# First attention of a fused four-layer block as one list of units, the threshold search behind it unrolled, and the second half of the first mixture layer as a pipeline

### What does this kernel compute?

```python
x = x + L0_xattn(ctx, layernorm(x), ...)   # 8 heads of 64; keys = norm(ctx) and gated latents: 77 + 512
x = x + L0_ffn(layernorm(x), ...)          # router, softmax, top 2 of 8, then the 256 best of 512 rows per expert
x = x + L1_xattn(layernorm(x), ctx, ...)   # 16 heads of 8
...
# L0_ffn
gate_scores = softmax(x @ w_gate_w + w_gate_b)
masked = gate_scores * top2_mask
route = masked / (masked.sum(axis=0) + EPS) * capacity      # sum over the batch: all four are needed
_, seq_ids = top_k(route.transpose(2, 0, 1), 256)           # per expert and batch
h = gelu(xg @ W1 + b1); o = h @ W2 + b2                     # of the rows taken, added back to their places
```

### What does the change do?

The first attention becomes one list of 160 units. The opening, with the maxima of batch 0, takes in the double norm of batch 1, the latent values and the first keys of batch 0. In each batch the 32 maxima of the next one stand in units 2 to 33; the copies of the keys for the maxima go from ScalarE to VectorE; latent values are made in units 13 to 25; transposes and projection of a batch go into its own later units and the first units of the next, as do its residual, the norm for the mixture layer (units 10 to 30) and its router and ranking (units 31 to 38). Only the last batch's norm and router are left in the mixture layer. Several tiles get a second buffer.

```diff
+            pe_first0(pe)
+            pe_scores0(pe, 0, 0)
+            pe_scores0(pe, 0, 1)
+            for b in range(B):
+                more = b < B - 1
+                for n in range(UNITS0):
+                    if n % 5 == 0 and n < 35:
+                        pe_keys0(pe, b, n // 5 + 1)
+                    elif n == 35 and more:
+                        pe_keys0(pe, b + 1, 0)
+                    if n < 38:
+                        pe_scores0(pe, b, n + 2)
+                    elif more:
+                        pe_scores0(pe, b + 1, n - 38)
+                    if b and n in (1, 2, 3):
+                        if n == 3:
+                            pe_turn0(pe, b - 1, 3)
+                        pe_project0(pe, b - 1, n - 1)
+                    if b and n == 5:
+                        pe_project0(pe, b - 1, 3)
+                    if more and n in KEYS_MAX:
+                        pe_keys_max(pe, b + 1, KEYS_MAX[n])
...
+                    if b and n == 29:
+                        pe_norm0(pe, norm_of(1, b - 1))
+                    if b and n == 31:
+                        pe_router0(pe, b - 1)
+                    if more and n == 35:
+                        pe_shift(pe, s, b + 1)
+                    if more and 0 <= n - MAX_FROM < STEPS0:
+                        pe_max0(pe, b + 1, n - MAX_FROM)
...
+                    pe_values0(pe, b, n)
```

VectorE's part of it, in the order of one unit:

```diff
+                    if more and 0 <= n - MAX_FROM < STEPS0:
+                        dve_max0(dve, b + 1, n - MAX_FROM)
+                    if more and n in KEYS_MAX:
+                        dve_keys_max(dve, b + 1, KEYS_MAX[n])
...
+                    if mA and n == 3:
+                        dve_scale(dve, mA)
+                        dve_stats(dve, mA, True)
+                    if mA and n == 7:
+                        dve_scale(dve, mA, True)
...
+                    if mB and n == 12:
+                        dve_scale(dve, mB)
...
+                    if b and n == 32:
+                        dve_chain0_shift(dve, b - 1)
+                    if b and n == 36:
+                        dve_chain0_scores(dve, b - 1)
+                    if b and n == 38:
+                        dve_chain0_rank(dve, b - 1)
```

```diff
-            with dve.Fori(0, 32 // UNROLL) as i:
-                for j in range(UNROLL):
-                    n = (i * UNROLL + j) * 4
...
+            for i in range(BITS):
+                n = 4 * i
```

```diff
-            with pe.Fori(0, B) as b:
...
-                pe_keep_clock(pe, 9)
...
-                pe_keep_clock(pe, 4)
-                pe.wait_ge(done, s["first"] + b + 1)
+            spread(0)
+            spread(1)
+            for b in range(B):
+                down(b)
+                if b < B - 2:
+                    spread(b + 2)
+                if b == 1:
+                    pe_norm(pe, norm_of(2, 0))
...
+            hidden_kept(0)
+            hidden_kept(1)
+            residual(0)
+            dve_stats(dve, norm_of(2, 0))
+            hidden_kept(2)
+            dve_scale(dve, norm_of(2, 0))
+            residual(1)
+            hidden_kept(3)
+            residual(2)
+            residual(3)
...
                         pe.wait_ge(m1["chain"], 7)
-                        pe_keep_clock(pe, 20)
```

More of the change, by code:

```diff
@@ L198, in build @@
         c0 = sems("c_", "seq xh xl neg")
-        m1 = sems("m_", "in_ cp sd chain up us pr bq bqf mm md")
+        m1 = sems("m_", "in_ mz cp sd chain up us pr bq bqf mm md")
         block = ctx.enter_context(nc.Block())
@@ L405, in pe_prep @@
                 nc.tensor.matmul(bank(7, KA), prod, ones8, start=False, stop=True).then_inc(m1["bq"], 1)
-        STEPS2 = {2 * k + 1: k for k in range(24)}
-        _free = [9 * b + u for b in range(B) for u in range(9) if not (b == 0 and u < 3 or u == 8 and b < B - 1)]
+        STEPS2 = {2 * k: k for k in range(24)}
+        _free = [9 * b + u for b in range(B) for u in range(9) if not (b == 0 and u < 3 or u == 8 and b < B - 1 or u == 7 and 0 < b < B - 1)]
         STEPS3 = {g: k for k, g in enumerate(_free[:28])}
@@ L597, in pool_prep @@
             else:
+                for c in range(0 if l else 4):
+                    nc.gpsimd.memset(VMl[c][:, :, 64], 0.0)
+                    nc.gpsimd.memset(VMh[c][:, :, 64], 1.0)
                 nc.gpsimd.memset(Vl.rearrange("p (n d) -> p n d", d=65)[:, :, 64], 0.0)
@@ L611, in pool_prep1 @@
             nc.gpsimd.tensor_scalar(prod, prod, SC[1], 1.0, ALU.mult, ALU.mult).then_inc(m1["pr"], 1)
+            pool.wait_ge(m1["in_"], 16)
+            nc.gpsimd.memset(mpart[0], 0.0).then_inc(m1["mz"], 1)
+            pool.wait_ge(m1["mz"], 1)
+            nc.gpsimd.memset(mpart[0][96:128, :], 1.0).then_inc(m1["mz"], 1)
+            pool.wait_ge(m1["mz"], 2)
+            n = 0
+            nc.gpsimd.tensor_scalar(negm, negm, NEG, 1.0, ALU.mult, ALU.mult).then_inc(m1["chain"], 1)
+            src = negm
+            for i in range(3):
+                n += 1
+                pool.wait_ge(m1["chain"], n)
+                nc.gpsimd.tensor_copy(mpart[i][0:KC, :], src).then_inc(m1["chain"], 1)
+                if i < 2:
+                    n += 1
+                    pool.wait_ge(m1["chain"], n)
+                    nc.gpsimd.tensor_tensor(mres, src, mpart[i][0:KC, :], ALU.subtract).then_inc(m1["chain"], 1)
+                    src = mres
             for g in range(4):
@@ L1092, in build, with pair0, pe_bank @@
         STEPS0 = 32
[L1094 to L1103, removed]
+        MAX_FROM = 2
+        KEYS_MAX = {4 * h - 1: h for h in range(2, 8)}
+        LATENT = {13: 0, 17: 1, 21: 2, 25: 3}
+        TURN = {13: 0, 23: 1, 33: 2}
+        bank2 = [None]
+        bank7 = [None]
+        def pair0(b, j):
+            return 3 if b == 0 and j % 2 else 0
+        def pe_bank(pe, b_, reader):
+            if b_[0]:
+                pe.wait_ge(*b_[0])
+            b_[0] = reader
         def pe_keys_max(pe, b, h):
[L1107 to L1110, removed]
+            pe.wait_ge(kq["kgh"], b + 1)
+            pe_bank(pe, bank7, (kmp["xh"], b * 8 + h + 1))
             nc.tensor.matmul(bank(7), Gh[:, h, :], kgh[:, b, :], start=True, stop=True).then_inc(kmp["xp"], 1)
@@ L1125, in pe_max0 @@
                 pe.wait_ge(kmp["xh"], b * 8 + h + 1)
+            if b and j == 0:
+                pe.wait_ge(N["xh"], b + 1)
+                pe.wait_ge(Z["nmT"], b)
+            if b:
+                pe.wait_ge(L[0]["mx"], b * STEPS0 + j)
+            elif j >= 2:
+                pe.wait_ge(L[0]["mx"], j - 1)
             xq = xh[:, b, 128 * q:128 * q + 128]
@@ new lines, in dve_keys0, with act_shift0, pe_scores0 @@
+        def dve_keys0(dve, b, h):
+            dve.wait_ge(kmp["mh"], b * 8 + h + 1)
+            nc.vector.tensor_tensor(MLl[:, h % 2, :], bank(2), MLh[:, h % 2, :], ALU.subtract).then_inc(kmp["ml"], 1)
+        def act_shift0(act, b):
+            act.wait_ge(Z["nmt"], b + 1)
+            nc.scalar.activation(nmTs[b % 2][0:ROWS, :], bank(0, 256).bitcast(BF16)[0:ROWS, :], ACT.Copy).then_inc(Z["nmT"], 1)
+        def pe_scores0(pe, b, n):
+            s = L[0]
+            g = b * 40 + n
+            h, c = divmod(n, 5)
+            if n == 0:
+                pe.wait_ge(Z["nmT"], b + 1)
+                pe.wait_ge(N["xl"], b + 1)
+            if g >= 2:
+                pe.wait_ge(s["ex"], g - 1)
+            if c == 0:
+                pe.wait_ge(kmp["ml"], b * 8 + h + 1)
+            if c < 4:
+                o, w = bank(3 + g % 2), 128
+                mh, ml = MLh[:, h % 2, 128 * c:128 * c + 128], MLl[:, h % 2, 128 * c:128 * c + 128]
+            else:
+                o, w = bank(3 + g % 2, S, KC), KC
+                mh, ml = Mh[:, b, h, :], Ml[:, b, h, :]
+            nc.tensor.matmul(o, mh, xh[:, b, :], start=True, stop=False)
+            nc.tensor.matmul(o, mh, xl[:, b, :], start=False, stop=False)
+            nc.tensor.matmul(o, ml, xh[:, b, :], start=False, stop=False)
+            nc.tensor.matmul(o, sel0[:, h:h + 1].to_broadcast([128, w]), nmTs[b % 2], start=False, stop=True).then_inc(s["sT"], 1)
@@ new lines, in pe_values0 @@
+        def pe_values0(pe, b, n):
+            s = L[0]
+            g = b * 40 + n
+            h, c = divmod(n, 5)
+            pe.wait_ge(s["pl"], g + 1)
+            if n == 0:
+                pe.wait_ge(vl["e"], b * 4 + 4)
+            if c == 0 and b * 8 + h >= 2:
+                pe.wait_ge(s["on"], b * 8 + h - 1)
+            w = 128 if c < 4 else KC
+            for q in range(QT):
+                vh, vlo = ([v[c][:, h, :] for v in LV[b % 2]] if c < 4 else
+                           [v[0:KC, (b * 8 + h) * 65:(b * 8 + h + 1) * 65] for v in (Vh, Vl)])
+                o = bank(5 + h % 2, 65, off=65 * q)
+                ph, pl = Ph[g % 3][0:w, 128 * q:128 * q + 128], Pl[g % 3][0:w, 128 * q:128 * q + 128]
+                nc.tensor.matmul(o, ph, vh, start=(c == 0 and q == 0), stop=False, skip_group_check=True)
```

(242 more changed lines are left out.)

270 lines of the change are left out of this document (117 added, 153 removed).

### Where does the old version spend its time?

How to read it: one execution, slowest core, us unless ns; L and a number is a source line. 1 busy time by engine, 2 the same in 40 slices (tenths; PEclk the granted TensorE clock), 3 DMA queues, 4 the chain that set the end, 5 groups by cost and what they waited for, 6 DMA issues and landing times.

```text
span 1454.6 us, 25628 instructions
## 1 busy us (share of the span) xinstructions
PE 1168.6 (80%) x9786; PEld 742.9 (51%) x9786; DVE 843.7 (58%) x2232; ACT 728.0 (50%) x1466; POOL 639.2 (44%) x633
## 2 busy tenths in 40 slices
PE   3679888898977799888777887776888968888766
PEld 2245555455545564444455563444545535566656
DVE  3746555565337844434456555445888775645488
ACT  2276575665863402434333323454767755555445
POOL 1065464654841461434311113452454545543356
PEclk9899999999985579899799997897999989999898
DMA  5000000000010100000000000001000000000000
GB/s 173 1 13 26 1 24 13 13 21 6 26 31 1 35 3 0 1 1 1 13 1 1 1 1 0 1 1 30 2 1 0 1 1 1 2 1 2 2 8 24
DMA packets 6178, 17.57 MB, mean 12 GB/s; under 512 B 1836, under 2 KB 2434, under 8 KB 5724
## 3 DMA queue, kind: packets, MB, share of 16 engines
q1 hardware_dynamic: 6060, 15.98, 3.7%
HBM read 14.85 MB, written 1.05 MB: 11 GB/s over the span
## 4 chain that ended last, share of the span: by engine, by line
PE 53%; DVE 25%; POOL 7%; ACT 7%; issue 6%; SPq 1%; DMA 0%; DVEq 0%; POOLq 0%; ACTq 0%
DVE xn L259 4%; PE ps L960 4%; POOL P L996 4%; PE ps L1608 3%; DVE mx L1136 3%; DVE mx L712 3%; PE ps L1766 2%; PE ps L1187 2%; PE ps L1127 2%; PE ps L1188 2%; PE ps L1189 2%; PE ps L1190 2%; PE ps L951 2%; PE ps L1755 2%; PE ps L1756 2%
## 5 line engine op out<-in xcount | busy, mean ns | idle before, releaser
L996 POOL TENSOR_TENSOR P<-P 128x512 bf16<-128x512 f32 (+1 forms) x304 | 353.4, 1178 | 344.4 <-ACT P L981 343.0
L978 ACT ACTIVATE P<-ps 128x512 bf16<-128x512 f32 (+1 forms) x272 | 162.2, 596 | 101.6 <-PE ps L1190 27.5
L981 ACT ACTIVATE P<-ps 128x512 f32<-128x512 f32 (+1 forms) x272 | 162.1, 596 | 19.0 <-POOL P L996 18.8
L1136 DVE TENSOR_REDUCE mx<-ps 128x1 f32<-128x589 f32 x128 | 95.9, 767 | 70.5 <-PE ps L1130 70.4
L712 DVE TENSOR_REDUCE mx<-ps 128x6 f32<-128x462 f32 x144 | 79.6, 580 | 83.9 <-PE ps L702 45.0
L259 DVE TENSOR_SCALAR xn<-x,mv,rstd 128x128 f32<-128x128 f32 x128 | 77.3, 664 | 31.9 <-POOL rstd L275 31.5
L1206 PE MATMUL ps<-V,P 128*128 128x65 bf16 (+1 forms) x640 | 76.2, 195 | 10.4 <-POOL P L996 9.7
L1608 PE MATMUL ps<-pw,work 128*128 128x128 f32 x384 | 55.6, 289 | 27.5 <-DVE work L1704 27.5
L1206 PEld LDWEIGHTS ps<-V,P 128*128 128x128 bf16 (+1 forms) x640 | 60.2, 98 | 30.8 <-POOL P L996 26.8
L1207 PE MATMUL ps<-V,P 128*128 128x65 bf16 (+1 forms) x640 | 75.9, 195 | 0.0
L1965 POOL TENSOR_SCALAR work<-work 128x512 f32<-128x512 f32 x36 | 35.0, 973 | 92.9 <-DVE work L1923 92.9
(11 more groups left out here) (400 smaller groups left out, 3649.5 us busy)
## 6 DMA issues: line engine op xcount, KB each, us to landing
work<-in_fw SPq DMA_DIRECT2D x12, 418.0 KB, 3.3
pw<-in_pw SPq DMA_DIRECT2D x1, 3264.0 KB, 12.3
attn<-in_selB SPq DMA_DIRECT2D x4, 308.0 KB, 3.8
x<-in_x SPq DMA_DIRECT2D x1, 1024.0 KB, 4.9
attn<-in_g SPq DMA_DIRECT2D x1, 1024.0 KB
out_x<-x SPq DMA_DIRECT2D x4, 256.0 KB, 2.1
attn<-in_g SPq DMA_DIRECT2D x1, 512.0 KB
V<-in_ctxP SPq DMA_DIRECT2D x1, 462.0 KB, 4.9
```

Of the source, the lines that this page charges most:

```text
L978: nc.scalar.activation(Ph[n % 3][0:rows, :], src, ACT.Exp, **kw)
L981: nc.scalar.activation(Pf[n % 2][0:rows, :], src, ACT.Exp, **kw).then_inc(s["ex"], 1)
L996: nc.gpsimd.tensor_tensor(Pl[n % 3][0:rows, :], Pf[n % 2][0:rows, :], Ph[n % 3][0:rows, :], ALU.subtract).then_inc(s["pl"], 1)
L1136: nc.vector.tensor_reduce(mx[:, q, h:h + 1], ps[:, p:p + 512 + KC], AX, ALU.max).then_inc(L[0]["mx"], 1)
```

### How fast was the old version?

| what | value |
|---|---|
| median time | 1462.8 us |
| profiled execution | 1456.38 us, span 1454.6 us, mean granted TensorE clock 0.898 |
| TensorE matmul busy | 1168.6 us (80%) |
| VectorE busy | 843.7 us (58%) |
| ScalarE busy | 728.0 us (50%) |
| GpSimd busy | 639.2 us (44%) |
| chain that ended last | PE 53%, DVE 25%, POOL 7%, ACT 7%, issue 6% |

### What happened to the run time?

Change in run time: -4.0%.

The changed kernel takes 1402.61 us (median; before 1461.94 us), a ratio of 0.9604 with a 95% interval of 0.9578 to 0.963. One of the four runs of the kernel before took 2963.12 us; the ratio compares the means without it.

What follows compares the result with a forecast made beforehand. The first attention was taken as bounded by TensorE wherever maxima and scores are mixed. Gains of 6 + 9 + 1 + 8 = 24 us, less 1 us for units moved later, gave 1440 us, 8 in 10 between 1408 and 1464.

Steps and rivals of the forecast that it cites:

- gains of 24 us in and behind the first layer: First attention 6 us, routing 9, search 1, second half of the first mixture layer with the norm behind it 8.
- the units moved later on: Units moved behind the first layer: a loss of 1 us, taken off the 24 us gained.
- First attention: Four batches of the first attention: part of TensorE's idling of 12 us or so per batch goes, 6 us gained.
- The opening grew as said: Start of the first attention: 32 maxima share VectorE with a whole double norm, about 14 us more before the first unit.
- 81, 91, 86, 71 forecast: Lengths in us forecast for the four batches of the first attention, behind the longer opening.
- The fear that TensorE would stand while VectorE runs a norm: First attention: with one pair of banks for the maxima, TensorE stands during a norm; one norm step takes 4 x 664 ns.
- some 20 us for each batch: VectorE's added work per first-attention batch, on 53 us before: eight copies of keys, a second norm, a routing chain.
- Routing: After the first attention: three of four batches leave the 30 us, one norm and chain remain, about 20 us; 9 gained.
- The search: Threshold search, 58.8 us: losing its loop is worth nearly nothing, 1 us in the sum, as TensorE's weight preparation sets the end.
- The second half: Second half of the first mixture layer, 34 us, and the norm behind it become a pipeline: 8 us gained.
- 13 forecast: The threshold search without its loop: perhaps 13 us shorter.
- its case of a slower kernel: VectorE's added work stalls TensorE in every batch, dropped fillers leave the clock at half through the pipeline: 1500 us; slower 0.06.

### Why was the prediction wrong?

The main cause of the gain is the new order, in the second mixture layer, of the 24 steps that prepare the third attention: alone it is worth about 30 us, and the prediction put it at a loss of 1 us. The forecast was 1440 us (1408 to 1464), from gains of 24 us in and behind the first layer, less 1 us for "the units moved later on". Measured were 1402.61 us in place of 1461.94 us, ratio 0.9604.

- **The step that failed: the moved units.** The 24 steps (a product on TensorE, a copy of it on ScalarE) were moved ahead of the down projection in TensorE's order, from odd units to even ones, and ScalarE's copy one unit later. That stage fell from 169.3 to 139.1 us, a gain of 30.2 us, more than half of the whole. With this order put back alone the changed kernel takes 1433.38 us and the stage 168.5 us; with it alone the kernel of before takes 1427.93 us, against 1457.13 us without it on that chip, and the stage 138.6 us. The gain needs nothing of the rest of the change.
- **The mechanism** was a ring of waits, from unit to unit, through three engines that each work in the order of their program: ScalarE's next Silu stood behind its copy of the step, the copy waited for TensorE's step, the step stood behind the down projection, and that waited for VectorE's product, which needs this unit's Silu. Before, VectorE waited 59.9 us for the Silu and ScalarE 69.8 us for the step; after, 9.5 and 7.8 us. Delaying ScalarE's copy alone leaves the stage at 140.4 us, moving TensorE's step alone at 145.9 us, neither at 170.3 us, and neither with the steps in odd units at 168.5 us. The Trainium skill, page "PSUM — Partial Sum Buffer", section "Engine vs sequencer instructions", says that the queues of ScalarE, VectorE and GpSimd are strictly first in, first out; the trace agrees: the Silu stood behind a copy that waited up to 6.6 us. The prediction gave no reason for its 1 us, and none of its rows lies in the second mixture layer.
- **The sum without this step came out near by luck.** With the old step order the rest of the change gained 23.8 us (1433.38 us against 1457.13), close to the 24 us forecast. But in that kernel all up to the end of the second attention gained 29.9 us, and the third attention and the third mixture layer lost 7.8 us, which the forecast did not have.
- **First attention: 6 us forecast, 11.2 measured.** The opening grew as said: the first subtraction of GpSimd went from 74.99 to 86.34 us, 11.4 us later (14 forecast). The batches took 79.3, 89.4, 83.2 and 74.0 us from first subtraction to first subtraction, the last to the attention's end (81, 91, 86, 71 forecast). The fear that TensorE would stand while VectorE runs a norm did not come true: in the four batches TensorE's matmuls are shown waiting 1.6 us for a maximum (15.3 before) and 14.1 us for GpSimd's subtractions (9.7 before). VectorE's busy time rose by 27.8 us over all four (from 177.7 to 205.5), where some 20 us for each batch had been reckoned.
- **Routing: 9 us forecast, 11.2 measured.** 19.1 us in place of 30.3, since one batch is left of four (the forecast's own 30 less about 20 would be 10).
- **The search: 1 us forecast, 1.8 measured, for the reason given, that another engine sets the end.** The weight preparation on TensorE at a clock of 0.51 ends last, 12.4 us behind the selection. Without its engine loop the search is 11.6 us shorter (13 forecast), and putting the loop back gives 1403.99 us, ratio 0.9615 against 0.9604.
- **The second half: 8 us forecast, 5.6 measured with the second attention behind it.** Up to that attention's first product alone it is 3.6 us (40.9 us before, 37.3 after). The pipeline has few gaps, but it ran without the filler matmuls (products that nobody reads), and the clock stayed at the lower level: its down projections came every 1.87 us, every 1.06 us before. The prediction had a clock that stays low only in its case of a slower kernel. The fillers were not put back alone, so that their absence is the cause is not shown.
- **Left open.** The third mixture layer is 2.4 us longer; the order of its preparation steps was changed too, and that was not tried alone. In six kernels with the new order there it took 139.5 to 142.2 us, in two with the old one 137.2 and 137.3 us. The fourth attention took 244.0 us, and 244.1 us with the search's loop put back, both at a granted clock of 0.89; in four more kernels with the same code there, which differ only in the second mixture layer, it took 237.6 to 238.5 us at 0.91 (before: 239.6 us at 0.91). Why is open. The gains of the first layer are read from the windows of its stages; of its parts only the search's loop was put back alone.

### What carries over to other kernels?

Before costing a moved instruction by its length, write down for each engine what stands ahead of it and what that waits for: side work in a pipeline is cheap only if no engine's next main instruction stands behind a piece that needs this unit's result from another engine. Waits that come back with each piece of side work, on three engines, each for the next, are the sign to look for; here one unit of delay at one engine opened the ring nearly whole. And a search that was 11.6 us shorter was worth nothing that the runs show, as another engine's preparation ended later.

### What did the runs show of the hardware?

TensorE's clock stayed at its lower level of 1.2 GHz while the profile shows the engine busy nearly all the time: in the second half of the changed kernel's first mixture layer it was busy for 40.22 of 41.3 us at a granted clock of 0.51. Before, nine filler matmuls of 512 columns ran there first; they took 4.02 us, the next nine 2.12 us, and the granted clock was 0.92 in that stage (519 to 553 us). In the changed kernel the clock was 0.50 to the end of the down projections (494.79 to 529.70 us); then six such fillers ran, and it was 0.66 from there to 533 us. Timelines of TensorE: the down projection before, one column block every 1.06 us,

```profile
525.02 0.71 PE L1484 MATMUL ps<-pw,work 128*128 128x128 f32 x4
525.66 0.48 PE L1486 MATMUL ps<-b2s,aT 32*128 x2
526.08 0.71 PE L1484 MATMUL ps<-pw,work 128*128 128x128 f32 x4
```

and after, every 1.87 us:

```profile
498.69 1.22 PE L1635 MATMUL ps<-pw,work 128*128 128x128 f32 x4
499.84 0.79 PE L1637 MATMUL ps<-b2s,aT 32*128 32x128 f32 x2
500.56 1.22 PE L1635 MATMUL ps<-pw,work 128*128 128x128 f32 x4
```

Over 16 column blocks that is 13 us (16 x 0.81), an estimate from these rows; fillers were not put back, so what they would cost and give back here was not tried. The Trainium skill, page "TensorE: Matmul & The Clock Gate", section "What's actually happening", says that the throttled state is the default and that activity releases it; the trace shows both levels, and a stretch that counts as busy in the profile in which the clock was not released.
